# A state-space layer with a mixture of experts: one weight load moved ahead, and some C products summed in pairs before they are turned

## What was changed

The raw buffer is laid out so that gate and up weights lie beside each other: the gate weights and three quarters of the up weights in the ring's space, the last quarter in `ffn_one`. All three loads are issued together, behind the B and C rows of the first chunk, and the later wait of the DMA queue for the split of the gate weights is gone. The layer-norm statistics of all sequences are taken at the start (VectorE, then GpSimd for the reciprocal roots), with buffers for 16 tiles in place of 4. From step 64 on, every second pair of steps (64 and 65, 68 and 69, ...) is no longer turned one step at a time: GpSimd adds the two `hc` products, and TensorE turns their sum once; `hc` has three buffers in place of two. That is 16 adds of 128x512 on GpSimd, and 16 times 4 turned tiles fewer on TensorE. The tables of all engines and the order of PSUM banks are new throughout; of the tables the diff shows the rows that bear on these three things.

```diff
@@ -47,120 +47,125 @@
 UNITS_OF_BLOCK = [FFNS * (2 if t1 - t0 == TILES else 1) for _, t0, t1 in BLOCKS]
 SPLITS = 8
 SPLIT_COLS = 2 * FFNS * D_FF // SPLITS
+UP_PART = (SPLITS // 2 - 1) * SPLIT_COLS
 
 
 
 
 
 STEP = 32
+
+PAIRED = (64, 68, 72, 76, 80, 84, 88, 92, 96, 100, 104, 108, 112, 116, 120, 124)
+HC_RING = 3
+
 PE_TABLE = {
...
-    "xn": (-200, -150, 65, 514, 1635),
+    "xn": (-200, -150, -2, 515, 1953),
...
 ACT_TABLE = {
...
-    "split": (193, 257, 258, 289, 385, 450, 545, 674),
+    "split": (289, 290, 291, 385, 386, 577, 579, 609),
...
 DVE_TABLE = {
-    "stats_a": (-210, -190, -1, 257, 1042),
...
+    "stats_a": (-210, -190, -1000, -1000, -1000),
...
 POOL_TABLE = {
-    "norm_a": (-1000, -100, 65, 385, 1411),
+    "norm_a": (-1000, -1000, 63, 257, 897),
...
+    "pair": (2178, 2242, 2434, 2561, 2689, 2753, 2945, 3009, 3201, 3265, 3396, 3585, 3714, 3841, 3909, 4033),
...
 SP_TABLE = {
...
-    "up_w": (2,),
...
@@ -174,7 +179,7 @@
         self.due = {(name, tick): i for name, ticks in table.items() for i, tick in enumerate(ticks)
                     if tick != -1000}
         ticks = [tick for _, tick in self.due]
-        self.span = range(min(ticks), max(max(ticks), STEP * STEPS) + 1)
+        self.span = range(min(0, *ticks), max(max(ticks), STEP * STEPS) + 1)
 
     def at(self, name, g):
 
@@ -191,6 +196,11 @@
 def step_at(g):
 
     return g // STEP if g % STEP == 0 and 0 <= g // STEP < STEPS else None
+
+
+def sums_to(m):
+
+    return m + 1 - sum(k <= m for k in PAIRED) + (m in PAIRED)
 
 
@@ -352,7 +362,7 @@
         u = sb("u", [P, ROT, TOKENS])
         bc = sb("bc", [P, 2, D_STATE, TOKENS])
         dbx = sb("dbx", [P, 2, 2, TOKENS])
-        hc = sb("hc", [P, 2, TOKENS])
+        hc = sb("hc", [P, HC_RING, TOKENS])
         yd = sb("yd", [P, HALVES, TOKENS])
 
         w_fold = yd[:, :, 0:D_INNER]
@@ -372,13 +382,18 @@
         conv_raw = flat_work[:, 2 * D_INNER:(2 + D_CONV) * D_INNER].rearrange("p (k c) -> p k c", k=D_CONV)
         tap_raw = (flat_work[:, (2 + D_CONV) * D_INNER:(2 + 2 * D_CONV) * D_INNER]
                    .rearrange("p (k c) -> p k c", k=D_CONV))
-        ffn_raw = flat_work[:, 0:FFNS * D_FF]
-
-        bn = {k: sb(f"bn_{k}", [P, TILES, 6]) for k in "abcf"}
-        mv = {k: sb(f"mv_{k}", [P, TILES, 2]) for k in "abcf"}
-        ve = {k: sb(f"ve_{k}", [P, TILES]) for k in "abcf"}
-        rs = {k: sb(f"rs_{k}", [P, TILES]) for k in "abcf"}
-        minus_mean = {k: sb(f"minus_mean_{k}", [P, TILES]) for k in "abcf"}
+
+        gate_raw = flat_work[:, 0:FFNS * D_FF]
+        up_raw = flat_work[:, FFNS * D_FF:FFNS * D_FF + UP_PART]
+        up_rest = ffn_one[:].rearrange("p a t d -> p (a t d)")[:, 0:FFNS * D_FF - UP_PART]
+
+
+        tiles_in = {"a": SEQS * TILES, "b": TILES, "c": TILES, "f": TILES}
+        bn = {k: sb(f"bn_{k}", [P, n, 6]) for k, n in tiles_in.items()}
+        mv = {k: sb(f"mv_{k}", [P, n, 2]) for k, n in tiles_in.items()}
+        ve = {k: sb(f"ve_{k}", [P, n]) for k, n in tiles_in.items()}
+        rs = {k: sb(f"rs_{k}", [P, n]) for k, n in tiles_in.items()}
+        minus_mean = {k: sb(f"minus_mean_{k}", [P, n]) for k, n in tiles_in.items()}
         shift = {k: sb(f"shift_{k}", [P, TILES]) for k in "bf"}
         lg = sb("lg", [P, TILES, N_EXPERTS])
         top = sb("top", [P, TILES, N_EXPERTS])
@@ -483,6 +498,7 @@
 
 
         summed = sem("summed")
+        paired = sem("paired")
 
         def at(*key):
 
@@ -512,7 +528,8 @@
 
             w, at = divmod(i * SPLIT_COLS, FFNS * D_FF)
             cols_i = slice(at, at + SPLIT_COLS)
-            return ffn_hi[:, w, cols_i], ffn_lo[:, w, cols_i], ffn_raw[:, cols_i]
+            raw = (gate_raw[:, cols_i] if w == 0 else up_raw[:, cols_i] if at < UP_PART else up_rest)
+            return ffn_hi[:, w, cols_i], ffn_lo[:, w, cols_i], raw
 
         def half_view(v):
 
@@ -530,6 +547,15 @@
             return [gz[:, rot(s, c), t, :] for c in halves for t in range(t0, t1)]
 
         block = ctx.enter_context(nc.Block())
+
+        def wait_slot(eng, m):
+
+            k = m - HC_RING
+            if k >= 0:
+                if k in PAIRED:
+                    eng.wait_ge(paired, PAIRED.index(k) + 1)
+                else:
+                    eng.wait_ge(summed, sums_to(k))
 
         @block.sync
         def _(sp):
@@ -545,8 +571,11 @@
                                  bc_scratch[s, i, r0:r1, cols_k].rearrange("(a n) t -> a n t", a=1)
                                  .to_broadcast([P, r1 - r0, cols_k.stop - cols_k.start])).then_inc(bc_loaded[i][j], 16)
 
-            def load_ffn(i):
-                sp.dma_start(ffn_raw, (gate_t, up_t)[i].rearrange("d e f -> d (e f)")).then_inc(ld_ffn[i], 16)
+            def load_ffn():
+                up = up_t.rearrange("d e f -> d (e f)")
+                sp.dma_start(gate_raw, gate_t.rearrange("d e f -> d (e f)")).then_inc(ld_ffn[0], 16)
+                sp.dma_start(up_raw, up[:, 0:UP_PART]).then_inc(ld_ffn[1], 16)
+                sp.dma_start(up_rest, up[:, UP_PART:]).then_inc(ld_ffn[1], 16)
 
             sp.dma_start(x[:, 0, 0:2], x_in[0][:, 0:2]).then_inc(ld_first_x, 16)
             sp.dma_start(conv_raw, conv_t.rearrange("(a k) c -> a k c", a=1)
@@ -571,7 +600,7 @@
                             load_bc(0, j)
 
                         sp.wait_ge(w_in_ready, 3)
-                        load_ffn(0)
+                        load_ffn()
                         sp.dma_start(w_out_sb[:], w_out).then_inc(ld_w_out, 16)
                         sp.dma_start(router_sb[:], router_t).then_inc(ld_router, 16)
                         sp.dma_start(bias_sb[:], bias_r.rearrange("(a e) -> a e", a=1)
@@ -583,9 +612,6 @@
                 for j in range(len(PIECES)):
                     if (k := SP_TICKS.at(f"bc{j}", g)) is not None:
                         load_bc(k, j)
-                if SP_TICKS.at("up_w", g) is not None:
-                    sp.wait_ge(ffn_w_ready, SPLITS // 2)
-                    load_ffn(1)
                 if (b := SP_TICKS.at("out", g)) is not None:
                     sp.wait_ge(out_ready, b + 1)
                     sp.dma_start(out[BLOCKS[b][0]][:, tile_slice(b)],
@@ -619,9 +645,14 @@
                     for i, (c, t) in enumerate(chunks):
                         nc.tensor.matmul(y_ps[:, i * P:(i + 1) * P], xc[:, c, t * P:(t + 1) * P], d_diag[:, c, :],
                                          start=(i == 0), stop=False, skip_group_check=True)
-                pe.wait_ge(hc_ready, m + 1)
+                if m in PAIRED:
+                    return
+                if m - 1 in PAIRED:
+                    pe.wait_ge(paired, PAIRED.index(m - 1) + 1)
+                else:
+                    pe.wait_ge(hc_ready, m + 1)
                 for i in range(len(chunks)):
-                    final = nc.tensor.matmul(y_ps[:, i * P:(i + 1) * P], hc[:, m % 2, i * P:(i + 1) * P], ident[:],
+                    final = nc.tensor.matmul(y_ps[:, i * P:(i + 1) * P], hc[:, m % HC_RING, i * P:(i + 1) * P], ident[:],
                                              is_transpose=True, start=False, stop=(n == D_STATE - 1),
                                              skip_group_check=True)
                 final.then_inc(summed, 1)
@@ -946,7 +977,7 @@
                                          scale=0.5).then_inc(half_ready, 1)
                 if (i := ACT_TICKS.at("split", g)) is not None:
                     hi, lo, raw = split_piece(i)
-                    act.wait_ge(ld_ffn[2 * i // SPLITS], 16)
+                    act.wait_ge(ld_ffn[2 * i // SPLITS], 32 if 2 * i >= SPLITS else 16)
                     high(hi, raw).then_inc(ffn_w_hi, 1)
                 if (v := ACT_TICKS.at("g", g)) is not None:
                     gate_silu(*UNITS[v])
@@ -956,7 +987,7 @@
                         if s >= 1:
 
                             act.wait_ge(u_pool, sized(k - 1, 1))
-                            act.wait_ge(summed, D_STATE * (first_pass(s) - 1) + 1)
+                            act.wait_ge(summed, sums_to(D_STATE * (first_pass(s) - 1)))
                         wait_full(act, "conv", k, i)
                         n = len(chunk_tiles(k)) * P
                         for j, c in enumerate(halves_in(k)[i]):
@@ -1003,12 +1034,12 @@
                 ins.then_inc(dve_link, 1)
                 dve.wait_ge(dve_link, links[0])
 
-            def stats(kind, tiles, tile):
+            def stats(kind, tiles, tile, first=0):
                 for t in tiles:
-                    final = nc.vector.bn_stats(bn[kind][:, t, :], tile(t))
+                    final = nc.vector.bn_stats(bn[kind][:, first + t, :], tile(t))
                 link(final)
                 for t in tiles:
-                    final = nc.vector.bn_aggr(mv[kind][:, t, :], bn[kind][:, t, :])
+                    final = nc.vector.bn_aggr(mv[kind][:, first + t, :], bn[kind][:, first + t, :])
                 final.then_inc(stats_ready[kind], 1)
 
             def scan(m):
@@ -1039,17 +1070,16 @@
```

(138 more changed lines are left out.)

## What the kernel has to compute

```python
x = x + LN(mamba(LN(x)));  x = x + LN(ffn(LN(x)))

# mamba: d_inner 256, d_state 16, conv over 4 tokens
xs, z = split(xn @ W_in);  xc = silu(conv(xs) + conv_b)
dbl = xc @ W_x;  dt = softplus(dbl[..., :64] @ W_dt + b_dt);  B, C = split(dbl[..., 64:])
h_t = exp(dt_t * A) * h_(t-1) + dt_t * xc_t * B_t           # per channel and state n
y_t = sum over n of h_t[n] * C_t[n]  +  xc_t * D
out = (y * silu(z)) @ W_out

# ffn: one shared and 8 routed experts, width 256, the best two weighted by a softmax
expert_e = (silu(x @ gate_e.T) * (x @ up_e.T)) @ down_e.T
ffn = shared + sum over e of comb[:, e] * expert_e
```

## Where the time went without the edit

| | us |
|---|---|
| median of 3 runs | 415.57 (412.07 to 419.53) |
| profiled execution, own time | 412.51 |
| its span in the profile | 410.7 |
| TensorE busy | 337.8 (82%) |
| VectorE busy | 334.3 (81%) |
| ScalarE busy | 315.5 (77%) |
| GpSimd busy | 288.1 (70%) |

### Profiler output for the unedited kernel

How to read it: one execution, slowest core, us unless ns; L and a number is a source line. 1 busy time by engine, 2 the same in 40 slices (tenths; PEclk the granted TensorE clock), 3 DMA queues, 4 the chain that set the end, 5 groups by cost and what they waited for, 6 DMA issues and landing times.

```text
span 410.7 us, 6893 instructions
## 1 busy us (share of the span) xinstructions
PE 337.8 (82%) x2244; PEld 292.7 (71%) x2244; DVE 334.3 (81%) x674; ACT 315.5 (77%) x591; POOL 288.1 (70%) x322
## 2 busy tenths in 40 slices
PE   6756832589998988976789999798899999999992
PEld 6655621459787867755668777587788887999992
DVE  4398823997999999999889999998889999994340
ACT  3796407786997995889679889997799879884853
POOL 4276942993778988679876965987647688738355
PEclk9997755686999999989989999999899999999998
DMA  7196890029540000098200009750000000000000
GB/s 203 51 290 221 271 343 12 0 67 347 203 195 15 3 0 2 9 346 360 113 0 15 1 6 283 308 242 2 2 0 2 1 3 0 27 1 2 27 2 26
DMA packets 16292, 41.07 MB, mean 100 GB/s; under 512 B 1632, under 2 KB 11040, under 8 KB 13568
## 3 DMA queue, kind: packets, MB, share of 16 engines
q1 hardware_dynamic: 16256, 40.63, 28.0%
HBM read 39.32 MB, written 1.31 MB: 99 GB/s over the span
## 4 chain that ended last, share of the span: by engine, by line
PE 23%; POOL 19%; DVE 17%; ACT 15%; issue 11%; DMA 7%; SPq 6%; POOLq 0%; DVEq 0%; ACTq 0%
PE shared L632 12%; DVE da L1028 10%; POOL dbx L1258 6%; PE shared L716 5%; SPq L544 5%; DMA ring<-up_t 3%; POOL dbx L1264 3%; ACT da L828 3%; ACT L828 3%; PE y_ps L624 2%; DMA bc_scratch<-dbl 2%; PE shared L754 2%; DVE ring L1062 2%; POOL ffn_sum L1275 2%; DVE hc L1049 2%
## 5 line engine op out<-in xcount | busy, mean ns | idle before, releaser
L1028 DVE TENSOR_TENSOR_SCAN da<-da,dbx 128x256 f32<-128x256 f32 (+1 forms) x128 | 118.9, 951 | 16.9 <-ACT da L828 16.3
L828 ACT ACTIVATE da<-dt,a_neg 128x256 f32<-128x256 f32 (+1 forms) x192 | 97.2, 541 | 18.6 <-DVE hc L1049 10.9
L624 PE MATMUL y_ps<-ident,hc 128*128 128x128 f32 x512 | 83.9, 296 | 32.9 <-DVE hc L1052 23.3
L624 PEld LDWEIGHTS y_ps<-ident,hc 128*128 128x128 f32 x512 | 64.1, 151 | 50.5 <-DVE hc L1052 27.3
L1264 POOL TENSOR_TENSOR dbx<-u,bc 128x1024 f32<-128x1024 f32 x31 | 73.3, 2368 | 22.2 <-DVE da L1028 12.5
L1258 POOL TENSOR_TENSOR dbx<-u,bc 128x1024 f32<-128x1024 f32 x32 | 76.1, 2379 | 17.7 <-DVE da L1028 17.4
L632 PE MATMUL shared<-x2t_hi,ffn_hi 128*128 128x256 f32 (+1 forms) x216 | 78.2, 362 | 8.9 <-ACT ring L842 4.3
L716 PE MATMUL shared<-down_sb,ring 128*128 128x128 f32 x576 | 72.6, 276 | 3.7 <-DVE ring L1062 2.1
L716 PEld LDWEIGHTS shared<-down_sb,ring 128*128 128x128 f32 x576 | 68.3, 192 | 6.7 <-issue 3.2
L632 PE MATMUL shared<-x2t_hi,ffn_lo 128*128 128x256 f32 (+1 forms) x216 | 71.1, 329 | 0.0
L632 PE MATMUL shared<-x2t_lo,ffn_hi 128*128 128x256 f32 (+1 forms) x216 | 70.9, 328 | 0.0
(11 more groups left out here) (144 smaller groups left out, 488.5 us busy)
## 6 DMA issues: line engine op xcount, KB each, us to landing
bc<-bc_scratch SPq DMA_DIRECT2D x18, 1024.0 KB, 7.7
bc<-bc_scratch SPq DMA_DIRECT2D x24, 512.0 KB, 9.1
bc<-bc_scratch SPq DMA_DIRECT2D x8, 256.0 KB, 4.9
ring<-gate_t SPq DMA_DIRECT2D x1, 1152.0 KB, 10.5
down_sb<-down_t SPq DMA_DIRECT2D x1, 1152.0 KB, 12.4
ring<-up_t SPq DMA_DIRECT2D x1, 1152.0 KB, 13.0
x<-x_in SPq DMA_DIRECT2D x3, 256.0 KB, 4.3
ring<-conv_t SPq DMA_DIRECT2D x1, 512.0 KB, 4.5
```

The source lines that it names most:

```text
L624: final = nc.tensor.matmul(y_ps[:, i * P:(i + 1) * P], hc[:, m % 2, i * P:(i + 1) * P], ident[:], is_transpose=True, start=False, stop=(n ...
L828: final = nc.scalar.activation(da[m % DA_RING][:, i * size:(i + 1) * size], dt[:, rot(s, c), pass_tokens(p)], ACT.Exp, scale=a_neg[:, c, n ...
L1028: final = nc.vector.tensor_tensor_scan(da[m % DA_RING][:, cols_i], da[m % DA_RING][:, cols_i], dbx[:, m // 2 % 2, m % 2, cols_i], carry[:, ...
```

## Expected

The DMA queue was taken to bound the kernel early, nearly full TensorE and VectorE late. 415.6 - 11.5 (standstill) - 3.6 (pairs) = 400.5 us, 391 to 409 in 8 of 10 cases.

## Measured

New time over old: 0.9669, so faster.

| | before | after |
|---|---|---|
| median | 413.82 us (4 runs, 411.86 to 419.53) | 399.23 us (4 runs, 398.27 to 400.26) |
| ratio, 95% interval | | 0.9669 (0.9612 to 0.9725) |
| span of the profiled execution | 410.7 us | 397.0 us |
| busy: TensorE, VectorE | 337.8, 334.3 us | 333.6, 336.0 us |
| busy: ScalarE, GpSimd | 315.5, 288.1 us | 322.8, 308.8 us |

What follows compares the result with a forecast made beforehand.

Steps and rivals of the forecast that it cites:

- Minus 11.5 us for the standstill: Early, at ScalarE's up-weight split: loading those weights earlier removes the stall and VectorE's 11.50 us wait, minus 11.5 us.
- Little comes back as a wait for B and C rows: Second pass: B and C rows arrive later but are first read well after the stalled step, so little is lost.
- Minus 3 to 4 us for the pairs: Late, TensorE and VectorE nearly full: pairing steps nets only 3 to 4 us of TensorE's 9.7, after waits.
- 9.7 us of TensorE freed: Late, TensorE's turning: 64 tiles fewer, at 0.152 us each, free 9.7 us, some of which shortens the end.
- adds that delay the scan: Late, GpSimd: 16 adds at 1.284 us, 20.5 us in all, stand between steps' inputs; part of them delays the scan.
- Nothing for the statistics: Middle of the kernel: taking statistics earlier removes small pieces there, counted as no gain.

## Afterwards

### Why the prediction was right in its sum, and where its terms were off

The forecast was 415.6 - 11.5 - 3.6 = 400.5 us: 11.5 us for a standstill that goes, 3.6 us for the pairs. The main cause of the gain is the early load of the up weights. In the kernel before, ScalarE stood still for 15.16 us for them, the decay of the next step lay behind their split, and VectorE's scan waited 11.50 us. That load alone, put into the kernel before, took it from 414.49 to 401.79 us (ratio 0.9702); put back late into the kernel after, it took that to 415.59 us, no faster than before (ratio 1.0045), with 15.89 us of waiting in VectorE's scan.

- **Minus 11.5 us for the standstill.** Held: with the early load alone in the kernel before, the recurrence was 11.1 us ahead at the start of step 16, and the kernel took 12.7 us less. VectorE's wait was the right measure, not ScalarE's 15.16 us: ScalarE stood from 49.1 us on, VectorE had work up to 54.3 us. The price belongs to the order, though: in the kernel after, with its new order of the engines, putting the load back late cost about 16 us (415.59 against 399.23 and 399.53 us).
- **Little comes back as a wait for B and C rows.** Held: the second pass started at 56.18 us, and GpSimd's only two waits for those rows up to 140 us, 1.35 and 1.25 us, lie before 27 us, at the first pass's rows, ahead of the up load in the queue. What the moved bytes did delay is the gate weights: with the load alone in the old order ScalarE waited 5.2 us for them instead of 3.32. The new order splits them later and has no such wait.
- **Minus 3 to 4 us for the pairs.** This step failed. The prediction saw both sides, 9.7 us of TensorE freed and adds that delay the scan, and put the net too high: none shows. With the pairs undone in the kernel after it took 400.89 us against 399.23 and 399.53 us with them (ratios to before 0.9678, 0.9669 and 0.9658, so under 1 us apart, with intervals of about 2 us to either side), and step 64 to the end took 220.6 against 220.9 us. The 9.7 us were too large to begin with: TensorE's busy time in that stretch is only 3.8 us shorter with the pairs. Of the 36.8 us of turning in the kernel without pairs, 13.9 lie beside another matmul, and up to the last scan the granted clock was 0.96 with pairs against 0.98 without; how much each has of it was not separated. With GpSimd's adds left out of the kernel after, and the turns still saved, the stretch took 218.4 us: the 64 tiles fewer are worth 2.2 us there (3.9 us by the ratios, across two chips), and the adds give back 2.5 us (3.1 us by the times, on one chip). What was left after the last scan took 43.9 us with pairs and 44.1 without, so the end was not shortened. That the rest of TensorE's time finds no use because VectorE is busy for 162.75 of the 176.96 us up to the last scan, and because the tables fix what TensorE does when, is argued and not shown. The adds are paid as waits in the same 176.96 us: TensorE 5.7 us for the summed products, VectorE 3.6 us in all for GpSimd's inputs and sums.
- **Nothing for the statistics.** Off, but in a way that no row of before could price. Put back between the steps of the kernel after, they cost 10 us (409.26 us): GpSimd's roots then stand ahead of the steps' inputs, GpSimd waits 14.6 us for statistics from 10 to 60 us, and VectorE waits 7.0 us for the inputs up to 110 us. Other places in the order were not tried. That is what the new order needs, and not a gain over the old one: new order, statistics and pairs together, without the early load, came to 415.59 against 414.49 us of before.

The sum came out because the standstill was measured well, and in part by luck. The forecast took 15.1 us off 415.6; by the ratio the kernel lost 13.7 us from 412.9 (399.23 / 0.9669), so a drop that was 1.4 us too large met a base that was 2.7 us too high. The whole change has a ratio of 0.9669, the early load alone 0.9702: all other parts together left about 0.3%, or 1.4 us, and the two intervals overlap. Why the new order is 4 us ahead by step 12, and why steps 64 to 127 take 4.4 us more than before with pairs and 4.2 without, was not taken apart further. The old order with the early load alone lost 3.1 us in the same steps of its traced execution, so the new order need not be the reason.

### What to carry to other kernels

An in-order engine that waits for a load holds up all that its list has behind that wait: look for the one long wait on a DMA, follow who waits for that engine next, and price it by the wait of the engine that carries the recurrence. Work moved from one nearly full engine to another that also feeds the path, here 64 turned tiles against 20 us of adds, gained nothing that could be measured; ask first what a free removal of that work would bring (here 2 to 4 us), and read what it frees from the engine's whole busy time, not from the time of its group of instructions. In a program whose order is fixed, putting one part back shows what the new order needs (10 us for the statistics) and not what that part gained over the old one, so undo and do-alone are both needed.

### What the runs showed of the hardware that was not expected

A small VectorE instruction can be held until a GpSimd instruction beside it ends. In the kernel after, from 206 to 209 us:

```profile
206.11 2.38 POOL L1294 TENSOR_TENSOR dbx<-u,bc 128x1024 f32<-128x1024 f32 x1
...
207.24 1.28 DVE L1121 CAST top_f<-top_at 128x8 f32<-128x8 uint32 x1
```

The cast of 8 columns took 1.28 us and ended at 208.52 us, just as GpSimd's instruction did at 208.49; in the kernel before the same cast took 0.14 or 0.15 us, and 0.27 us the one time it ran beside a GpSimd instruction. The eight traces have 48 of these casts: 12 ran beside a GpSimd instruction, and each of them ended 0.02 to 0.03 us after it; the other 36 took 0.14 or 0.15 us. The Trainium skill, in "SBUF — State Buffer", section "Who interferes with whom", says that VectorE and GpSimd share one pair of ports as an exclusive lock, and that a cast can be among the instructions that need it. By that rule the cast waits out the GpSimd instruction, and the traces agree to 0.03 us. The product of `hc` (one operand in PSUM, one in SBUF) shows nothing of it: 0.687 us on average before (L1049), 0.688 us after (L1079), with 20.7 us more of GpSimd's work.

The recurrence can lose several us to TensorE's lower clock. In the profiled execution with the early load alone in the kernel before (403.98 us; its other runs took 399.62 to 403.02) the windows from 191 us read (length, busy us of PE, PEld, DVE, ACT and POOL, granted clock, DMA share, GB/s), with the same steps of the kernel before behind them:

```profile
191.00:201.00 10.00, 5.32 (x26) 3.79 (x25) 7.77 (x17) 7.91 (x13) 9.52 (x12) 0.76 0.00 0
201.00:211.00 10.00, 10.00 (x37) 8.63 (x37) 6.20 (x20) 5.18 (x7) 4.09 (x4) 0.55 0.04 14
...
202.00:212.00 10.00, 5.84 (x30) 4.30 (x29) 8.24 (x17) 8.38 (x14) 9.13 (x12) 0.83 0.00 0
212.00:222.00 10.00, 9.76 (x60) 8.18 (x59) 9.69 (x28) 8.60 (x14) 6.69 (x7) 1.00 0.04 14
```

After a stretch with 5.32 us of matmuls in 10 the granted clock was 0.55, near the lower of its two levels (1.2 of 2.4 GHz), just when TensorE had work without a gap: its 128x512 matmuls started 0.43 us apart there, and 0.23 us apart from 210 us on, at 1.00. In the kernel before, the stretch after 5.84 us of matmuls in 10 had a granted clock of 1.00. The recurrence was 11.25 us ahead at step 72 and 3.8 us less at step 80. Whether this is what sets executions of one kernel apart is not shown: over the whole span the run of 403.98 us has a mean granted clock of 0.939, that of 399.62 us 0.935.
